# Order of TensorE's work in a cross-attention step: both other products of a unit between its two plain-score units

### What is the reference?

```python
q = (x @ q_w.T).reshape(B, N, H, D)              # B=64, N=274, H=8, D=16
kv = (x @ kv_w.T).reshape(B, N, 2, H, D)
k, v = (kv[:, :, 0], kv[:, :, 1])
k = jnp.concatenate([k[halfB:], k[:halfB]], axis=0)   # keys and values of the partner image
v = jnp.concatenate([v[halfB:], v[:halfB]], axis=0)
scores = jnp.einsum('bnhd,bmhd->bhnm', q, k) / jnp.sqrt(jnp.float32(C))
prob = jax.nn.softmax(scores, axis=-1)
out = jnp.einsum('bhnm,bmhd->bndh', prob, v).reshape(B, N, C)
```

### Which lines change?

In each of the six slots the second other product now stands ahead of the slot's second plain unit instead of behind it. No product, wait or buffer is added or taken out, and the orders of the other engines stay.

```diff
                     score_quad(T, s, base, 0)
                     plain_unit(T, s.at(1), base, 0)
                     value_group(T, s, base, 1)
+                    project(T, s, base, "K0")
                     plain_unit(T, s.at(1), base, 1)
-                    project(T, s, base, "K0")
                     score_quad(T, s, base, 1)
                     plain_unit(T, s.at(1), base, 2)
                     project(T, s, base, "K1")
+                    max_job(T, s, base, "M1")
                     plain_unit(T, s.at(1), base, 3)
-                    max_job(T, s, base, "M1")
                     score_quad(T, s, base, 2)
                     plain_unit(T, s.at(1), base, 4)
                     project(T, s, base, "Q0")
+                    back(T, s, base, "E0", (0, 1))
                     plain_unit(T, s.at(1), base, 5)
-                    back(T, s, base, "E0", (0, 1))
                     score_quad(T, s, base, 3)
                     plain_unit(T, s.at(1), base, 6)
                     value_group(T, s, base, 0)
+                    back(T, s, base, "E1", (2,))
                     plain_unit(T, s.at(1), base, 7)
-                    back(T, s, base, "E1", (2,))
                     score_quad(T, s, base, 4)
                     plain_unit(T, s.at(1), base, 8)
                     project(T, s, base, "Q1")
+                    max_job(T, s, base, "M0")
                     plain_unit(T, s.at(1), base, 9)
-                    max_job(T, s, base, "M0")
                     score_quad(T, s, base, 5)
                     plain_unit(T, s.at(1), base, 10)
                     values(T, s, base, wv)
+                    turn_rows(T, s, base)
                     plain_unit(T, s.at(1), base, 11)
-                    turn_rows(T, s, base)
```

### Where does the old version spend its time?

How to read it: one execution, slowest core, us unless ns; L and a number is a source line. 1 busy time by engine, 2 the same in 40 slices (tenths; PEclk the granted TensorE clock), 3 DMA queues, 4 the chain that set the end, 5 groups by cost and what they waited for, 6 DMA issues and landing times. The chain is left out here.

```text
span 7248.0 us, 174003 instructions
## 1 busy us (share of the span) xinstructions
PE 6504.0 (90%) x56074; PEld 4587.3 (63%) x56074; DVE 4851.0 (67%) x11472; ACT 3732.4 (51%) x7618; POOL 2790.2 (38%) x3188
## 2 busy tenths in 40 slices
PE   6989998899988999889997299999969999999998
PEld 4656666666666666666666144444457777777777
DVE  2235556555565555655556757777679999999999
ACT  1125555455554555545555145555525555555555
POOL 0012222222222222222222612222137777777877
PEclk8879999899998999989999679999959999999999
DMA  9950000000000000000000000000000000000000
GB/s 163 189 89 0 0 0 2 3 0 0 0 2 3 0 0 0 2 3 0 0 0 1 0 1 0 0 0 0 1 24 5 5 5 5 5 5 5 5 5 6
DMA packets 85206, 96.83 MB, mean 13 GB/s; under 512 B 7090, under 2 KB 80867, under 8 KB 81987
## 3 DMA queue, kind: packets, MB, share of 16 engines
q1 hardware_dynamic: 85059, 94.93, 7.0%
HBM read 85.93 MB, written 8.98 MB: 13 GB/s over the span
## 5 line engine op out<-in xcount | busy, mean ns | idle before, releaser
L1282 DVE TENSOR_REDUCE big<-plain 99x4 f32<-99x788 f32 (+2 forms) x1792 | 1559.3, 870 | 1370.3 <-PE plain L566 1366.0
L1806 POOL TENSOR_TENSOR att<-vaug,att 128x550 f16<-128x550 f32 x768 | 1055.4, 1393 | 278.7 <-DVE att L1637 278.7
L1049 ACT ACTIVATE att<-score 99x792 f32<-99x792 f32 x1024 | 850.2, 830 | 566.2 <-PE score L597 552.9
L597 PE MATMUL score<-big 32*99 32x198 f32 x8192 | 969.6, 355 | 3.0 <-ACT att L1049 2.1
L1692 POOL CAST big<-big 128x396 f16<-128x396 f32 (+1 forms) x320 | 173.2, 541 | 1655.7 <-ACT big L990 1634.7
L1167 ACT ACTIVATE vaug<-plain,vec_f 128x275 f32<-128x275 f32 x1024 | 447.3, 486 | 599.2 <-PE plain L884 346.8
L597 PEld LDWEIGHTS score<-big 32*99 32x99 f32 x8192 | 617.3, 164 | 171.3 <-issue 66.1
L566 PE MATMUL plain<-big 32*99 32x197 f16 (+2 forms) x5632 | 629.8, 280 | 54.1 <-DVE big L1282 47.5
L566 PEld LDWEIGHTS plain<-big 32*99 32x99 f16 (+1 forms) x5632 | 268.9, 120 | 546.1 <-issue 296.1
L1637 DVE CAST att<-vaug 128x550 f16<-128x550 f32 x768 | 471.1, 653 | 7.1 <-ACT vaug L1167 4.9
L1619 DVE TENSOR_TENSOR vaug<-vaug,parts 128x275 f32<-128x275 f32 x512 | 460.9, 900 | 17.6
(11 more groups left out here) (201 smaller groups left out, 12777.0 us busy)
## 6 DMA issues: line engine op xcount, KB each, us to landing
big<-in_x SPq DMA_DIRECT2D x43, 588.0 KB, 9.5
big<-in_x SPq DMA_DIRECT2D x43, 567.0 KB, 12.4
att<-in_x SPq DMA_DIRECT2D x21, 588.0 KB, 9.4
att<-in_x SPq DMA_DIRECT2D x21, 567.0 KB, 12.3
vaug<-in_w SPq DMA_DIRECT2D x16, 256.0 KB, 2.8
out<-h SPq DMA_DIRECT2D x64, 49.5 KB
out<-h SPq DMA_DIRECT2D x64, 49.0 KB
h<-in_txt SPq DMA_DIRECT2D x1, 2464.0 KB
```

The costliest lines, as they stand in the source:

```text
L597: mm = pe.matmul(score2[0:rows, j, (t * T.nq if len(tiles) > 1 else 0):][:, 0:T.nq], kf[lo:lo + HROWS, T.kv(n).u, h0 // 4, col:col + rows] ...
L1049: act.activation(ring[0:rows, w % T.ring, :, 0:len(tiles) * T.nq], score2[0:rows, :, 0:len(tiles) * T.nq], ACT.Exp).then_inc(T.exp_ready, 1)
L1282: dve.tensor_reduce(cols, src[:, :, :, 0:T.nk], AX.X, ALU.max, negate=True).then_inc(T.max_taken, 1)
L1806: pool.tensor_tensor(hid16[e % 4][:, 1, k:k + 2, :], hid[:, e % 2, k:k + 2, :], hid16[e % 4][:, 0, k:k + 2, :], ALU.subtract).then_inc(e_l ...
```

### What were the times without the change?

| what | value |
|---|---|
| time, median of 3 runs | 7266.77 us (7216.98 to 7304.03) |
| profiled execution, own time | 7249.99 us, span 7248.0 us |
| TensorE matmul busy, whole span | 6504.0 us (90%) |
| VectorE busy, whole span | 4851.0 us (67%) |
| ScalarE busy, whole span | 3732.4 us (51%) |
| L1282 reductions, stretch 4450 to 5050, mean of one | 0.727 us |
| L566 plain matmul, same stretch, mean of one | 0.295 us |
| L1060 exponentials, same stretch, mean of one | 1.087 us |

### What did the forecast say?

TensorE was taken to set the pace in cross-attention; slot growths from waits on VectorE, net of waits given back, made +2.5 us a step, times 64 +158 us, taken as 150: 7417 us, range 7350 to 7465.

### Did it help?

Change in run time: +2.4%.

The changed kernel takes 7420.15 us (median of 10 runs, 7381.74 to 7453.94) against 7233.78 us for the kernel before (10 runs, 7210.84 to 7304.03): ratio 1.0245, 95% interval 1.021 to 1.028. The medians differ by 186 us. Later sets of runs of the kernel before had medians of 7240.38 us (13 runs) and 7251.81 us (19 runs), against which the change costs 180 and 168 us. The profiled execution took 7394.16 us, with a span of 7392.1 us, 144.1 us above the profiled span of before.

The account below looks back on a forecast made before the run.

Parts of the forecast that it names:

- 2.5 us more a step: Cross-attention step of 16.27 us: slot growths add up to +2.5 us, times 64 steps +158 us, taken as 150.
- The slot of P2: Slot starting at plain unit P2 in cross-attention: forecast to grow by 0.16 us.
- 1.11 us: Closest start-to-start distance of two plain units on TensorE, since the second waits for VectorE's reduction.
- a wait of 0.36 us for the reduction, six times a step: Between a slot's second plain unit and the next slot's first, the quad alone covers 0.75 of 1.11 us; 2.2 us a step.
- three moved products are held by VectorE: Three moved products wait on VectorE; M0 starts no sooner than 1.64 us after P8, making that slot 3.14 against 2.58 us.
- the clock stays at full: TensorE's clock in cross-attention: claimed to stay at full, since each gap is well under a microsecond.
- 7417 us: Whole kernel time predicted, range 7350 to 7465; slower by over 1% was given 0.88.

### Why was the prediction right, and where it was not?

The names used here: plain units (P0 to P11) are the short float16 products that share one pair of PSUM banks, so each waits until VectorE has reduced the one before; a quad is a float32 score product; a slot is one quad, two plain units and two other products, and is named by its first plain unit. Among the products that the change moved ahead of a slot's second plain unit are M0 and M1 (turned maxima), E0 and E1 (turned outputs) and T (turned rows); they take turns in one bank, and each needs VectorE to have read the one before it.

**The main cause.** In the new order TensorE waits for VectorE in two places: for the reduction of a slot's second plain unit, because only a quad now runs meanwhile, and for VectorE to read the bank of a product that was moved ahead of that unit. An undisturbed step went from 16.26 to 18.90 us, and TensorE's waits in it from 0.71 to 3.79 us. With VectorE reading those banks one unit earlier and nothing else changed, the step fell to 16.39 us and the kernel took 7238.54 us, as long as the kernel before (ratio 0.9994). With the cross-attention reductions halved in length it took 7252.73 us (ratio 0.9997); but the old order gained from that too, and with halved reductions in both the two orders still differed by 1.22 us a step.

**Forecast: 2.5 us more a step. Right:** 2.64 us. By slots (us, from the start of one even plain unit to the next; the last column has the banks read early in both orders):

| slot | before | growth forecast | growth measured | growth with banks read early |
|---|---|---|---|---|
| P0 | 3.22 | 0.31 | 0.35 | 0.36 |
| P2 | 2.29 | 0.16 | 0.00 | 0.00 |
| P4 | 2.60 | 0.58 | 0.65 | 0.01 |
| P6 | 2.92 | 0.52 | 0.56 | 0.37 |
| P8 | 2.58 | 0.56 | 0.63 | 0.01 |
| P10 | 2.66 | 0.34 | 0.44 | 0.12 |

The slot of P2 is a miss: it did not grow at all. The other five were each a little short, in part because two plain units with a quad and a wait between them start 1.14 us apart, and not 1.11 us. The misses cancel in the sum.

**Forecast: a wait of 0.36 us for the reduction, six times a step. Right in size:** 0.36 us, and 0.34 us where M1 comes first. But it is the smaller part of the loss. With every bank read early, six such waits remain, 2.12 us a step against 0.49 us in the old order, which would make 1.63 us; yet the new order costs only 0.87 us there. Almost all of it stands in the slots of P0 and P6 (0.36 and 0.37 us), where the old order had no wait inside the slot that could come back. In the slots of P2, P4 and P8 the old order's own wait of 0.16 us comes back, and closer packing returns the rest: in the new order the quad starts within 0.08 us of the plain unit ahead of it, where a product of all 128 rows started 0.25 us after it. By the kernel's text an odd plain unit uses rows 64 to 127 of the array and the quad begins with rows 0 to 63. The Trainium skill, TensorEngine Tiling (Array Packing), Key Properties, says that different tiles of the array can execute in parallel. The starts agree with it; that it is the reason was not tested by itself.

**Forecast: three moved products are held by VectorE, M0 starting no sooner than before. Right:** M0 waits 0.70 us (0.22 before), E0 0.51 us, T 0.44 us. E1, which the forecast does not have, also starts 0.18 us later than with its bank read early. This is the larger part, 1.77 of 2.64 us a step. T's wait stood only in the sum for its slot. Nor was the wait of 0.22 us before M0 all that VectorE's late reading cost the old order: with the banks read early its step fell by 0.74 us, to 15.52 us.

**Forecast: the clock stays at full, since each gap is well under a microsecond. Wrong.** In the profiled run the granted clock dropped to half now and then (0.50 from 4674 to 4676 us), and 14 of the steps took about 0.5 us more, some 7 us in all. With three of the six slots changed (those of P4, P6 and P8), the step at full clock was 18.12 us, shorter than with all six, and yet the kernel took 7634.44 us (ratio 1.054), at a mean granted clock of 0.72 from 4400 to 5150 us. No wait of TensorE in that stretch was longer than 0.7 us. The Trainium skill, TensorE: Matmul & The Clock Gate, describes this under "A second HAM failure mode: psum-queue depth-cycling": frequent short idling between groups of matmuls as PSUM banks cycle can make the clock swing between its two levels. The trace agrees in part: waits of 0.34 to 0.70 us went with levels of 0.50 and 1.00, but with all banks read early six waits of 0.34 to 0.36 us a step left the clock at 1.00.

**The total.** 7417 us was forecast and 7420.15 us measured, and that close a hit is luck. The forecast was 150 us over a median of 7266.77 us; with more runs the kernel before has a median of 7233.78 us, so the base was 33 us too high and the rise, 186 us by medians, 36 us too small. The profiled pair rose by 144.1 us only: there the clock came up about 60 us earlier at the start of cross-attention (1.00 from 4190 us, against 4250 us before), and the first five steps took 16 us less than before. How much of the rise is the clock can be read from runs with the same mean granted clock: at 0.937 the kernel before took 7246 to 7255 us (four runs) and the changed kernel 7405 us (one run), some 150 to 160 us more, about what 2.64 us in each of some 60 steps gives. The rest goes with a lower clock: a median of 0.934 to 0.935 over the runs of the changed kernel, and of 0.938 to 0.939 before. In either kernel 0.01 of mean clock goes with about 54 us (an estimate, by a straight line through the runs), so this is some 20 us.

### What carries over to other kernels?

When two engines pass one buffer back and forth, look at what runs on the first between hand-over and return, and keep it about even on both legs: here the quad alone covered about 0.75 us of a return of 1.11 to 1.14 us, the quad and one more product covered all of it, and what is too much on one leg is missing on the other. Where the other leg had a wait of its own, the move gave that back and cost nothing; where it had none, it cost the full 0.36 us. A product that is moved earlier also meets its own buffer earlier; before moving it, check where its reader stands in the other engine's fixed order, and move the reader with it. And take the sum per step as a sum at full clock: an order that fits well can still be decided by what its short waits do to the clock.

### What did the runs show of the hardware that was not expected?

The granted clock of TensorE fell to half in kernels with no wait of TensorE above 0.7 us, and not in the order of how much it waited. Mean granted clock in cross-attention, with the step at full clock: kernel before 1.00 (16.26 us), all banks read early 1.00 (15.52 us in the old order, 16.39 us in the new), all six slots changed 0.98 (18.90 us), all six changed with the waits before E0 and T taken away 0.80 (17.50 us), three slots changed 0.72 (18.12 us). The busy time of a step does not sort the last three either: 14.99 of 18.90 us, 14.53 of 17.50 us and 15.36 of 18.11 us.

What sets these three apart from the others is the longest wait, that of 0.70 us before M0. These three kernels have it, and the clock fell in them. In the others M0 waits 0.22 us (kernel before), 0.41 us (new order with halved reductions), 0.16 us (old order with halved reductions) or not at all (banks read early in either order), and no fall stands in their traces from 4400 to 5000 us. The falls also stand at this place. From 4300 to 5190 us, read in slices of 0.5 us, the traces show 12 falls with all six slots changed, 21 with the waits before E0 and T taken away and 20 with three slots changed, and each begins between 0.3 us before and 2.4 us after the start of an M0 that had waited 0.70 us. Two examples, each with the start of M0 and the clock just after it; first the kernel with the waits before E0 and T taken away, then the changed kernel:

```profile
4603.74 0.72 PE L581 MATMUL misc<-ident,big 77*128 77x77 f32 x3 [0.70 <-DVE on L1332]
4604.00:4606.00 2.00, 2.00 (x15) 0.86 (x14) 1.08 (x2) 0.17 (x1) 1.77 (x3) 0.50 0.00 0
```
```profile
4671.53 0.46 PE L581 MATMUL misc<-ident,big 77*128 77x77 f32 x3 [0.70 <-DVE on L1332]
4674.00:4676.00 2.00, 2.00 (x15) 1.38 (x16) 1.30 (x6) 0.95 (x3) 0.67 (x1) 0.50 0.00 0
```

Reading E0 and E1 early as well, which took the wait before M0 away with that before E1, brought the mean clock from 0.80 back to 1.00. Most waits of 0.70 us were not followed by a fall (12 falls in some 47 steps of the changed kernel), and the wait before M0 was not changed alone, so what else has to come together is open, as is why the clock stayed low so much longer with three slots changed.
